# Weight preparation spread over three engines, and the next projection issued before the scores

## The diff under test

Six of the twelve chunks that are centred (0, 1, 2, 5, 9, 13) are now centred by ScalarE alone: eight activations sum each head's columns, eight more subtract the mean and scale. For the others the multiplication by the input scale is joined to the high and low halves, and GpSimd centres unscaled words. GpSimd also makes the low halves of the six. The steps stand earlier in each engine's order, the loads start earlier, and the stores and loads around the last two inverses are issued in another order. A run of idle matmuls is cut from 30 to 20. In stage 2 the values' chunk gets a PSUM bank of its own, chunk 3 follows chunk 2, and chunk 0 of each unit is issued ahead of the scores of the unit before it.

```diff
+BY_ACT = (0, 1, 2, 5, 9, 13)
 class WeightCut:
-    def by_input(self, act, n):
-        self.wait_loaded(act, n)
-        if self.is_scaled(n):
-            ...
-            for k in range(KT):
-                i = act.activation(self.slot(n)[:, k, :], self.slot(n)[:, k, :], ACT.Copy,
-                                   scale=self.insc[:, 2 * s + k:2 * s + k + 1])
-            i.then_inc(self.scaled, 1)
+    def center_by_act(self, act, n):
+        act.wait_ge(self.minus, 1)
+        means = self.wmean[:, n % self.NSLOT]
+        aside = self.region[:, self.free + n * KT * 512:self.free + (n + 1) * KT * 512].rearrange("p (k h d) -> p k h d", k=KT, d=P)
+        parts = [(k, h) for k in range(KT) for h in range(4)]
+        for k, h in parts:
+            i = act.activation(aside[:, k, h], self.heads(n, k)[:, h], ACT.Copy, accum_out=means[:, 4 * k + h:4 * k + h + 1],
+                               scale=self.minsc[:, self.in_scale(n, k)] if self.is_scaled(n) else -WS / P)
+        i.then_inc(self.averaged, 1)
+        act.wait_ge(self.averaged, self.count(self.by_act, n))
+        for k, h in parts:
+            d = self.heads(n, k)[:, h]
+            i = act.activation(d, d, ACT.Identity, bias=means[:, 4 * k + h:4 * k + h + 1],
+                               scale=self.insc[:, self.in_scale(n, k)] if self.is_scaled(n) else WS)
+        i.then_inc(self.shifted, 1)
+        act.wait_ge(self.shifted, self.count(self.by_act, n))
     def high(self, act, n, dst):
+        if self.by_act(n):
+            self.center_by_act(act, n)
+            i = act.activation(dst, src, ACT.Copy)
+        else:
+            if self.by_pool(n):
+                act.wait_ge(self.centered, self.count(self.by_pool, n))
+            if self.is_scaled(n):
+                for k in range(KT):
+                    i = act.activation(dst[:, k], src[:, k], ACT.Copy, scale=self.insc[:, self.in_scale(n, k)])
...
-    def low(self, v, n, high, dst):
+    def low(self, eng, n, high, dst):
+        eng.wait_ge(self.high_done, n + 1)
+        if self.by_act(n):
+            eng.tensor_tensor(dst, self.slot(n), high, ALU.subtract).then_inc(self.low_pool, 1)
...
 stage 1, sync
-                inverse(1)
                 blocks(11)
+                inverse_out(1)
                 lanes(2)
+                inverse_in(1)
                 sp.wait_ge(proj_ready, NUNIT)
                 sp.wait_ge(gate_ready, 6)
+                for n in range(cut.NSLOT):
+                    cut.load(sp, n)
...
                 off_diagonal(2)
-                inverse(2)
-                for n in range(cut.NSLOT, EARLY):
+                cut.load(sp, 4)
+                cut.load(sp, 5)
+                inverse_out(2)
+                inverse_in(2)
+                for n in range(6, EARLY):
                     cut.load(sp, n)
 stage 1, tensor
-                keep_running(30)
+                keep_running(20)
 stage 1, scalar: cut_step(0) to cut_step(8) stand between n2_copy(2) and on_high(4), where cut_step(0) to cut_step(3) stood
 stage 1, gpsimd
+                cut.low_step(pool, 0)
                 scale_v(2, 0)
                 scale_v(2, 1)
+                cut.low_step(pool, 1)
                 rms(1, 0)
                 rms(1, 1)
-                for n in range(4):
-                    cut.center(pool, n)
+                cut.center(pool, 4)
+                cut.low_step(pool, 2)
+                cut.low_step(pool, 5)
+                cut.center(pool, 6)
+                cut.center(pool, 8)
                 rms(2, 0)
                 rms(2, 1)
...
                 deviation(0)
+                cut.center(pool, 12)
                 deviation(1)
-                for n in range(6, EARLY):
-                    cut.center(pool, n)
+                cut.low_step(pool, 13)
+                cut.center(pool, 14)
 stage 1, vector
-                        if 0 <= s - seen(g) < 14:
+                        if 0 <= s - seen(g) < 14 + 2 * g:
...
+                cut.mean(v, 6)
+                cut.mean(v, 8)
+                cut.low_step(v, 6)
+                cut.low_step(v, 7)
                 mean_square(2, 0)
                 mean_square(2, 1)
...
                 residual(2)
                 residual(3)
+                cut.mean(v, 12)
                 normalise(0)
                 normalise(1)
-                for n in range(6, EARLY):
-                    cut.dve_step(v, n)
+                cut.low_step(v, 11)
+                cut.mean(v, 14)
+                cut.low_step(v, 12)
+                cut.low_step(v, 14)
+                cut.low_step(v, 15)
 stage 2, tensor
-        tq, scb, ptb = pb("tq"), pb("scb"), pb("ptb")
+        vb, scb, ptb = pb("vb"), pb("scb"), pb("ptb")
                 def unit(l, n, m, te):
+                    if n is not None:
+                        scores(n)
                     if m is not None:
-                        chunk(m, 0)
                         chunk(m, 1)
                         chunk(m, 2)
+                        chunk(m, 3)
                     if te is not None:
                         project(te, l)
                     if l is not None:
                         values(l)
                     if m is not None:
                         turn(m, 0)
-                        chunk(m, 3)
                         turn(m, 1)
                         turn(m, 2)
                     if n is not None:
                         turn_p(n, te)
-                    if m is not None:
-                        scores(m)
+                    if m is not None and (m.reg is not None or m.off + 1 < UN * NT):
+                        chunk(m.after(), 0)
```

More of the change, by code:

```diff
@@ L54, in before, with after @@
         return Tile(self.off - n, self.reg, self.stride)
+    def after(self):
+        return Tile(self.off + 1, self.reg, self.stride)
     @property
@@ L160, in __init__ @@
         self.prm = sb("prm", [12 + 8 + 6 + 32])
+        self.minsc = sb("minus_scales", [8])[:]
         self.insc = self.prm[:, 4:12]
@@ L166, in __init__ @@
         self.loaded = [sem(f"raw_loaded{i}") for i in range(self.NSLOT)]
-        self.scaled, self.summed, self.mean_done = sem("w_scaled"), sem("w_summed"), sem("w_mean")
-        self.centered, self.high_done, self.low_done = sem("w_centered"), sem("w_hi"), sem("w_lo")
+        self.summed, self.mean_done, self.centered = sem("w_summed"), sem("w_mean"), sem("w_centered")
+        self.minus, self.averaged, self.shifted = sem("w_minus"), sem("w_averaged"), sem("w_shifted")
+        self.high_done, self.low_done, self.low_pool = sem("w_hi"), sem("w_lo"), sem("w_lo_pool")
     def chunks(self, what, *units):
@@ L196, in load @@
         if n >= self.NSLOT:
-            last = self.order[n - self.NSLOT][0]
-            sp.wait_ge(self.high_done if last == "wp" else self.low_done, n - self.NSLOT + 1)
+            if self.order[n - self.NSLOT][0] == "wp":
+                sp.wait_ge(self.high_done, n - self.NSLOT + 1)
+            else:
+                self.wait_low(sp, n - self.NSLOT)
         dst = self.slot(n)
@@ L220, in mean, with in_scale, heads @@
-    def mean(self, v, n):
[L222 to L227, removed]
+    def in_scale(self, n, k):
+        _, u, c = self.order[n]
+        s = ((0, 0, 2, 3) if u < UN // 2 else (1, 1))[c]
+        return slice(2 * s + k, 2 * s + k + 1)
+    def heads(self, n, k):
+        return self.slot(n)[:, k, :].rearrange("p (h d) -> p h d", d=P)
@@ L228, in mean, with by_act, by_pool, wait_low @@
+    def by_act(self, n):
+        return n in BY_ACT
+    def by_pool(self, n):
+        return self.is_centered(n) and not self.by_act(n)
+    def wait_low(self, eng, n):
+        own = self.by_act(n)
+        eng.wait_ge(self.low_pool if own else self.low_done, sum(self.by_act(m) == own for m in range(n + 1)))
+    def mean(self, v, n):
+        self.wait_loaded(v, n)
         means = self.wmean[:, n % self.NSLOT]
         v.tensor_reduce(means, self.slot(n).rearrange("p k (h d) -> p (k h) d", d=P), AX.X, ALU.add).then_inc(self.summed, 1)
-        v.wait_ge(self.summed, self.count(self.is_centered, n))
+        v.wait_ge(self.summed, self.count(self.by_pool, n))
@@ L231, in mean @@
         v.tensor_scalar(means, means, -1.0 / P, None, ALU.mult).then_inc(self.mean_done, 1)
     def center(self, pool, n):
[L235 to L238, removed]
+        heads = self.slot(n).rearrange("p k (h d) -> p (k h) d", d=P)
@@ new lines, in center, with minus_scales @@
+        pool.wait_ge(self.mean_done, self.count(self.by_pool, n))
+        pool.tensor_tensor(heads, heads, over(self.wmean[:, n % self.NSLOT], 2, [P, 8, P]), ALU.add).then_inc(self.centered, 1)
+    def minus_scales(self, act):
+        act.activation(self.minsc, self.insc, ACT.Copy, scale=-1.0 / P).then_inc(self.minus, 1)
+    def center_by_act(self, act, n):
[14 more added lines that the diff above has]
+        act.wait_ge(self.shifted, self.count(self.by_act, n))
@@ L240, in high @@
     def high(self, act, n, dst):
         src = self.slot(n)
```

(140 more changed lines are left out.)

4 lines of the change are left out of this document (1 added, 3 removed).

## What the kernel has to compute

```python
x = _layernorm(x + attn(x, ...))        # stage 1: gated delta rule, 12 heads, 16 sequences of 64 tokens
# stage 2, _xattn_ref: two branches (self, and a context of 64 tokens), 16 query heads, 8 key heads, d = 128
ln_out = _ln(hidden_states, ln_w, ln_b)
q = _ln(_fp8_linear_pertensor(ln_out, wq, ...), qln_w, qln_b)      # the norm is over each head's 128 columns
k = _ln(_fp8_linear_pertensor(ln_out, wk, ...), kln_w, kln_b)
v = _fp8_linear_pertensor(ln_out, wv, ...)
core = softmax(q @ k.T / sqrt(d)) @ v                              # the same with qx, kx, vx for the context
out = einsum(_div_clamp_fp8(cat, proj_smooth), wproj)
x = _layernorm(x + out)
x = _layernorm(x + _ffn_ref(x, ...))    # stage 3
```

## The kernel as it stood

| | |
|---|---|
| time, median of 3 runs | 930.19 us (927.4 to 933.99) |
| the profiled execution's own time | 933.95 us |
| its span | 932.1 us |
| TensorE busy | 734.6 us (79%) |
| VectorE busy | 673.5 us (72%) |
| ScalarE busy | 490.9 us (53%) |
| GpSimd busy | 361.0 us (39%) |
| mean granted TensorE clock | 0.905 |
| from 304 to 365 us: TensorE, VectorE, ScalarE, GpSimd busy | 18.2, 44.6, 23.9, 29.8 us |
| from 400 to 744 us: TensorE, VectorE, ScalarE, GpSimd busy | 289.2, 280.7, 225.8, 161.3 us |

### Its profile

How to read it: one execution, slowest core, us unless ns; L and a number is a source line. 1 busy time by engine, 2 the same in 40 slices (tenths; PEclk the granted TensorE clock), 3 DMA queues, 4 the chain that set the end, 5 groups by cost and what they waited for, 6 DMA issues and landing times. The chain is left out here.

```text
span 932.1 us, 19114 instructions
## 1 busy us (share of the span) xinstructions
PE 734.6 (79%) x6958; PEld 490.8 (53%) x6958; DVE 673.5 (72%) x1272; ACT 490.9 (53%) x1411; POOL 361.0 (39%) x435
## 2 busy tenths in 40 slices
PE   4798788878889800577888898989889567999996
PEld 2254455546657500244556565655656434777775
DVE  5888897779794687579987778777877757344443
ACT  4498656525223334578666766676676353222221
POOL 1945453344342454666544544454434203000000
PEclk9899999779769965789999999999999758999999
DMA  6111104111612233012400000000000300000000
GB/s 191 33 38 26 33 10 78 29 21 42 192 37 57 68 96 123 31 47 91 157 1 2 1 0 0 0 0 0 0 0 1 128 0 1 7 7 7 11 6 12
DMA packets 59266, 36.91 MB, mean 40 GB/s; under 512 B 41184, under 2 KB 50240, under 8 KB 59200
## 3 DMA queue, kind: packets, MB, share of 16 engines
q1 hardware_dynamic: 59200, 36.03, 13.8%
HBM read 30.99 MB, written 5.03 MB: 39 GB/s over the span
## 5 line engine op out<-in xcount | busy, mean ns | idle before, releaser
L1755 POOL TENSOR_TENSOR rq<-rq,mhalf 128x4 f32<-128x4 f32 x96 | 98.2, 1022 | 7.5
L1049 POOL TENSOR_TENSOR acc<-acc,far 128x488 f32<-128x488 f32 x54 | 57.8, 1073 | 103.6 <-DVE acc L1182 103.6
L1182 DVE SCALAR_TENSOR_TENSOR acc<-ring,cw,acc 128x504 f32<-128x504 f32 x108 | 79.1, 734 | 20.8 <-ACT far L876 19.5
L1754 POOL TENSOR_TENSOR rq<-ms,epsw 128x4 f32<-128x4 f32 x96 | 20.4, 212 | 146.7 <-ACT sq L1671 146.6
L614 PE MATMUL ring<-region 128*128 128x512 f16 (+1 forms) x156 | 53.7, 360 | 24.2 <-DVE acc L1182 13.0
L875 ACT ACTIVATE acc<-ring,cw 128x512 f32<-128x512 f32 x54 | 36.9, 683 | 58.7 <-PE ring L616 57.9
L2201 POOL TENSOR_TENSOR rs<-mv,eps 128x1 f32<-128x1 f32 x8 | 1.5, 190 | 143.1 <-DVE mv L2290 143.1
L1671 ACT ACTIVATE sq<-pjA 128x128 f32<-128x128 f32 x128 | 33.6, 278 | 38.9 <-PE pjA L1559 38.9
L615 PE MATMUL ring<-region 128*128 128x512 f16 (+1 forms) x156 | 54.1, 360 | 0.0
L616 PE MATMUL ring<-region 128*128 128x512 f16 (+1 forms) x156 | 53.7, 359 | 0.0
L1559 PE MATMUL pjA<-region,xq 128*128 128x512 f16 x192 | 52.1, 396 | 2.0 <-DVE qn L1842 1.1
(11 more groups left out here) (334 smaller groups left out, 2361.3 us busy)
## 6 DMA issues: line engine op xcount, KB each, us to landing
region<-in_w SPq DMA_DIRECT2D x16, 512.0 KB, 3.7
region<-in_wu SPq DMA_DIRECT2D x6, 704.0 KB, 6.3
region<-in_wproj SPq DMA_DIRECT2D x8, 512.0 KB, 5.6
gs<-in_w SPq DMA_DIRECT2D x4, 640.0 KB, 6.0
region<-in_wd SPq DMA_DIRECT2D x4, 512.0 KB, 6.9
ud_dram<-region SPq DMA_DIRECT2D x48, 32.0 KB, 1.7
Ue<-ud_dram SPq DMA_DIRECT2D x3, 512.0 KB, 3.4
yd_dram<-Yn SPq DMA_DIRECT2D x3, 512.0 KB, 2.7
```

Source lines behind the costliest of these rows:

```text
L1049: pool.tensor_tensor(a[:, :, 3:], a[:, :, 3:], f[:, :, 0:T - 3], ALU.add).then_inc(summed, 1)
L1182: i = v.scalar_tensor_tensor(dst, src, cw[:, c, 3 - tap:4 - tap], dst, ALU.mult, ALU.add)
L1755: pool.tensor_tensor(rq[:, c], rq[:, c], mhalf[:], ALU.pow).then_inc(rq_done.sem, 1)
```

## A guess before measuring

Two places were taken to bound the kernel where the change acts: stage 1's weight-preparation tail and the 32-unit attention loop, with TensorE and VectorE waiting. 930 - 17 - 18 = 895 us, range 878 to 917 us.

## On the chip

Faster: a run takes 3.9% less time than it did.

The changed kernel takes 893.12 us (median of 4 runs, 892.08 to 898.41) against 929.57 us before (median of 4). The ratio is 0.961, with a 95% interval of 0.956 to 0.967, so 36.5 us are gone. The profiled execution took 892.08 us, its span is 890.2 us. Busy times fell little: TensorE 718.7 us (before 734.6), VectorE 660.2 (673.5), ScalarE 512.2 (490.9), GpSimd 365.2 (361.0). What went is mostly waiting.

What follows compares the result with a forecast made beforehand.

Steps and rivals of the forecast that it cites:

- the weight tail: End of stage 1, after X is normalised: of 30.5 us about 13 stay, chunks 12 to 15 still open; 17 us go.
- the attention: Stage 2 loop, 32 units: an earlier projection and less VectorE waiting save about 18 us.
- one projection moved ahead of the scores: Attention loop, TensorE: the next projection starts 1.5 us sooner, and ScalarE's squares with it.
- the values' projection, the fourth: Attention loop: given its own bank, it stops waiting for the first scale; no separate size given.
- 0.6 us a unit less waiting on VectorE: Attention loop: of VectorE's waits before the next unit's first and second scales, about 0.6 us per unit should go.
- a second that was assumed to be as long: Attention loop: VectorE's wait before the second scale, assumed equal to the 0.91 us before the first.
- The feared slowdown: Attention loop: VectorE waits in every unit for scores behind a 1.04 us projection; 946 us, called unlikely.
- A term that was mis-sized: Stage 1 weights: ScalarE centres a chunk in sixteen short activations, 278 ns each, some 4.5 us a chunk.
- The last inverse hardly moves: Stage 1, last inverse: it hardly moves although weight preparation now starts during it; no size given.

## Review

### Why the prediction was right

The kernel was forecast at 895 us, as 930 less 17 for the weight tail and less 18 for the attention. It took 893.1 us against 929.6, and both terms hold: 16.8 us in the tail and 20.9 us in the attention, stage by stage in the profiles. The mechanisms were the ones that were forecast; that the sum came within 2 us is partly luck, as the sizes below show.

**The main cause, in the attention: one projection moved ahead of the scores.** Before, TensorE waited for the key's affine, took the scores, and only then began the next unit's first projection, so that ScalarE's squares, GpSimd's factor and VectorE's scale all started late. With the change stage 2 takes 364 us instead of 385. With the projection alone put back behind the scores, and the values' new bank and earlier projection kept, it takes 387 us again (918.1 us in all); with the projection ahead and the values' projection back in its old place it takes 366 us (897.1 us in all). The forecast also gave a share of the gain to the values' projection, the fourth, which with a bank of its own no longer waits for the first scale. That was too generous: alone it brings nothing, and beside the projection ahead it brings 2.4 us of stage length, no more than the scatter, since the same changed stage lasted 363.7 to 365.9 us in other kernels.

**The size there.** Forecast were 0.6 us a unit less waiting on VectorE, put at about 18 us (32 times 0.6 are 19). It came from one wait of 0.91 us that was seen in a unit and a second that was assumed to be as long. The second is 0.56 us in that unit of the kernel before:

```profile
586.16 0.69 DVE L1842 TENSOR_TENSOR qn<-pjB,rq 128x512 f32<-128x512 f32 x1 [0.56 <-POOL rq L1755]
```

Measured over 24 units: VectorE's wait for the factor fell from 40.4 to 17.5 us and that for the scores from 1.9 to nothing, while 9.0 us of a new wait for the output projection came up; net 0.65 us a unit, 21 us in 32. So the old waits shrank by about 1.0 us a unit, more than was forecast, and a wait that the forecast didn't name took 0.4 us back: the size is right partly by luck. The new wait belongs to the values' earlier projection, behind which TensorE now begins the output projection: with that place and without the projection ahead it is 6.6 us in a like stretch, with the projection ahead and the old place 1.2 us. What remains in the loop is mostly VectorE's own work, 203.5 of 238 us.

**The feared slowdown**, scores that come late because a projection stands in front of them, did not come: VectorE's wait for the scores, 1.9 us in 24 units before, is not among its waits in the changed kernel. In one unit of it the scores are done at 616.0 us and VectorE is free for them at 616.8; its quantising of the values covers them.

**The weight tail.** Forecast was that 13 of 30.5 us would be left, with chunks 12 to 15 open. Left are 14.0 us with chunks 11 to 15. The cause is the earlier start, into time that ScalarE had free between the start of the last inverse and the normalisation (busy 33 of 109 us before, 62 of 110 now; GpSimd 44 and 49): ten chunks were open at the normalisation before, five are now. With the same division of the work but the steps at their old places, the tail is 40 us and the kernel at 927.3 us is as slow as the one before, 928.9 us beside it. The division matters because of where the free time is: with the early places and no centring on ScalarE, VectorE has the means and low halves in the middle of the inverse, which then ends 13 us later, and the kernel takes 900.1 us.

**A term that was mis-sized.** ScalarE's centring was put at 4.5 us a chunk, sixteen short activations priced as squares of 278 ns. The sixteen take 6.4 us, eight sums at 0.385 us and eight shifts in 3.19 us, and 7.5 us with the high half of 1.06 us behind them. The changed kernel's groups of sums, of accumulator reads and of shifts (count, busy us, mean ns of one, idle before):

```profile
L262 ACT ACTIVATE region<-region,minus_scales 128x128 f32<-128x128 f32 x48 | 18.5, 388 | 0.1
L262 ACT ACTIVATION_READ_ACCUMULATOR region<-region,minus_scales 128x1 f32 x48 | 9.0, 188 | 0.0
L268 ACT ACTIVATE region<-region,wmean,prm 128x128 f32<-128x128 f32 x48 | 19.1, 481 | 0.2
```

The forecast suffered little, since nearly all of it lies in free time; in the tail, where one such chunk (13) stands in front of the next, VectorE waits 7.5 us, and with no centring on ScalarE the tail is 2.6 us shorter.

The Trainium skill, in "ScalarE: Activation LUTs", section "What ACT_TABLE_LOAD costs", gives an activation 186 ns plus 0.833 ns an element, and about 93 ns more for each per-partition operand. By that an activation of 128 columns with scale and bias both per partition takes an estimated 479 ns; the trace has 481 ns for the shifts, and agrees.

**The last inverse hardly moves**, as forecast, though the transfers around it were issued in another order. That order starts it 10 us sooner (VectorE takes up the loaded blocks at 232.4 instead of 242.5 us), and it ends at 274.7 us instead of 273.8. Part of the head start is lost at once, in the changed kernel's timeline:

```profile
236.62 3.63 PE L792 MATMUL gram<-V,Xf 64*64 64x32 f32 x64 [14.77 <-DMA Xf<-yd_dram]
...
241.96 0.69 DVE L1340 TENSOR_TENSOR region<-ring,region 128x512 f16<-128x512 f32 x1 [5.24 <-ACT region L1006]
```

TensorE waits 14.77 us for a solve's matrix, which is loaded after the blocks, and VectorE waits 5.24 us in the middle of its inverse for ScalarE's copy of the turn behind that solve. Whether another place for that step would save time no run shows.

### What to carry to other kernels

Where units follow one another through several engines, look at TensorE's order around the last wait of a unit: work of the next unit that needs nothing from this one belongs in front of that wait, if it has a bank of its own. Preparation for a later stage is worth moving only into time in which the engine that takes it is free, and off the engine that sets the pace there; a division of work that is slower by the chunk can still win in that place, and loses where the chunks are the only work left. Take the stages' lengths from every profile, also of stages that were not touched: here 3.8 us of the difference of the two spans belonged to none of the change.

### What the runs showed of the hardware

VectorE and GpSimd get in each other's way on SBUF. The same four normalising instructions take twice as long beside a GpSimd subtraction as without one, in the changed kernel:

```profile
331.49 2.96 DVE L1361 TENSOR_SCALAR X<-w,mv,rs 128x256 f32<-128x256 f32 x4
331.66 1.99 POOL L250 TENSOR_TENSOR region<-region,wmean 128x1024 f32<-128x1024 f32 x1 [3.55 <-DVE wmean L244]
...
335.04 1.38 DVE L1361 TENSOR_SCALAR X<-w,mv,rs 128x256 f32<-128x256 f32 x4 [0.59 <-POOL rs L1137]
```

The four instructions take 2.96 us beside the subtraction of 1.99 us and 1.38 us without it. The longest of the eight takes 1.985 us, the median 0.408 us, so one of them is held up and not all; in the kernel before it is the same, with 1.978 us beside a subtraction of 1.89 us. The Trainium skill, in "SBUF — State Buffer", section "SBUF: two separate sides", says that the two engines share a pair of ports, and that for some of VectorE's instructions whichever engine starts first holds the pair for its whole instruction; the 1.58 us that are added to one instruction, beside 1.99 us of GpSimd, agree with that. So this work on GpSimd is not wholly free for VectorE.

Eight short activations cost ScalarE three times one long one. Eight sums of 128 columns follow each other at 0.385 us, each with a read of the accumulator of 0.19 us behind it, and the eight shifts at 0.40 us, though they sum nothing: each eight take 3.2 us where one activation over the whole chunk of 1024 columns takes 1.06 us. What the summing alone adds no pair of rows shows.
